# Routing half of the tokens inside attention, and the routed experts ahead of the shared one

**Profiler page.** The page is one execution under the profiler, slowest core; times in us unless marked ns, Lnnn a source line. Parts: engine busy times, 40 slices in busy tenths (PEclk is TensorE's granted clock), DMA queues, the critical chain, the costliest instruction groups (busy, mean ns, idle before and its releaser), DMA issues. The chain is left out here.

```text
span 1701.7 us, 27530 instructions
## 1 busy us (share of the span) xinstructions
PE 1461.5 (86%) x9262; PEld 843.8 (50%) x9263; DVE 1212.7 (71%) x2256; ACT 656.7 (39%) x1089; POOL 362.9 (21%) x537
## 2 busy tenths in 40 slices
PE   5999999999999999999999999999360989999600
PEld 3455544545455454545545455554150878667500
DVE  6867777776877877787786877767658557666852
ACT  4744444444444444444444444444260222111100
POOL 1100011010000100000010001000000777537475
PEclk9999999999999999999999999999685999999855
DMA  9100000000000000000000000000040225556422
GB/s 363 42 2 2 2 1 2 2 2 2 2 2 2 2 2 2 2 2 2 2 2 1 2 2 2 2 1 2 11 139 3 69 73 176 164 143 176 123 76 58
DMA packets 111642, 70.74 MB, mean 42 GB/s; under 512 B 32513, under 2 KB 103713, under 8 KB 111521
## 3 DMA queue, kind: packets, MB, share of 16 engines
q1 hardware_dynamic: 103184, 51.95, 10.4%
q0 software_dynamic: 8192, 16.79, 3.5%
q10 hardware_dynamic: 144, 0.39, 0.1%
HBM read 32.67 MB, written 35.65 MB: 40 GB/s over the span
## 5 line engine op out<-in xcount | busy, mean ns | idle before, releaser
L836 DVE TENSOR_REDUCE part_max<-ps_mx 128x2 f32<-128x256 f32 (+1 forms) x379 | 363.1, 958 | 207.5 <-PE ps_mx L402 134.5
L688 ACT ACTIVATE probs_t<-ps_st 128x1024 f32<-128x1024 f32 (+3 forms) x384 | 311.5, 811 | 400.5 <-PE ps_st L382 341.7
L305 POOL TENSOR_SCALAR_AFFINE_SELECT probs_t<-probs_t 128x256 f32<-128x256 f32 x256 | 111.2, 434 | 1081.9 <-ACT probs_t L688 1081.9
L427 PE MATMUL ps_o<-probs_t,v_two 128*64 128x512 f32 (+3 forms) x1536 | 330.8, 509 | 0.1
L906 DVE TENSOR_TENSOR sums<-sums,probs_t 128x1024 f32<-128x1024 f32 (+3 forms) x256 | 218.1, 852 | 17.1 <-POOL probs_t L305 16.6
L382 PE MATMUL ps_st<-q_hi,k_hi 64*128 64x512 f32 (+2 forms) x768 | 174.1, 450 | 1.4 <-DVE part_max L836 1.4
L382 PEld LDWEIGHTS ps_st<-q_hi,k_hi 64*128 64x128 f32 x768 | 71.6, 183 | 193.0 <-issue 152.3
L427 PEld LDWEIGHTS ps_o<-probs_t,v_two 128*64 128x64 f32 x1536 | 78.9, 135 | 142.8 <-issue 105.2
L1439 POOL DMA_INDIRECT sorted_h<-h,slot x128 | 122.8, 959 | 125.6 <-POOLq L1111 86.9
L1449 POOL DMA_INDIRECT fetched<-sorted_y,slot x128 | 123.0, 961 | 88.9 <-issue 38.4
L398 PE MATMUL ps_mx<-k_hi,q_hi 64*128 64x256 f32 (+1 forms) x758 | 134.3, 350 | 6.4 <-DVE part_max L836 4.3
(11 more groups left out here) (272 smaller groups left out, 2349.5 us busy)
## 6 DMA issues: line engine op xcount, KB each, us to landing
sorted_h<-zeros SPq DMA_DIRECT2D x24, 512.0 KB, 6.9
rows<-sorted_h SPq DMA_DIRECT2D x48, 256.0 KB
sorted_y<-y_rows SPq DMA_DIRECT2D x48, 256.0 KB
xs<-in_L_attn_x_BSE SPq DMA_DIRECT2D x4, 512.0 KB, 9.5
inv_row<-inv_parts SPq DMA_DIRECT2D x128, 4.0 KB
raw<-in_L_ffn_gate_w SPq DMA_DIRECT2D x8, 256.0 KB, 3.3
raw<-in_L_ffn_up_w SPq DMA_DIRECT2D x8, 256.0 KB, 3.8
raw<-in_L_ffn_down_w SPq DMA_DIRECT2D x8, 256.0 KB, 4.3
```

The source lines that it names most:

```text
L305: nc.gpsimd.affine_select(out=d, in_=d, compare_op=ALU.is_ge, fill=0.0, base=0, pattern=[[0, 2], [1, P]], channel_multiplier=-1).then_inc( ...
L427: last = mm(ps_o[cols, off:BANK], v_two[:, p // 2 % 2, kb, p % 2, cols], probs_t[:, u % RING, hd, off:BANK], start=(kb == 0), stop=(kb == ...
L688: nc.scalar.activation(probs_t[:, u % RING, :, off:BANK], ps_st[:, u % 2, :, off:BANK], ACT.Exp).then_inc(exp_done, 1)
L836: nc.vector.tensor_reduce(part_max[:, :, m], banks[:, :, 0:n], AX.X, ALU.max, negate=True).then_inc(max_done, 1)
```

**Old kernel.**

| what | value |
| --- | --- |
| measured, median of 3 runs | 1704.11 us (1701.81 to 1708.49) |
| the profiled execution | 1703.47 us, its span 1701.7 us |
| PE busy | 1461.5 us (86%), x9262 |
| DVE busy | 1212.7 us (71%), x2256 |
| ACT busy | 656.7 us (39%), x1089 |
| POOL busy | 362.9 us (21%), x537 |
| HBM over the span | 32.67 MB read, 35.65 MB written, 40 GB/s |

**Reference program.**

```python
h = layernorm(x) * (1 + ca) + sa                  # x: 4 x 1024 x 128; mod = silu(c) @ wmod gives sa, ca, ga, sb, cb, gb
q, k, v = h @ w_q, h @ w_k, h @ w_v               # 16 heads of 64
probs = softmax(causal_mask(q k^T / sqrt(64)))    # over 1024 keys
x = x + ga * ((probs v) @ w_o)
h = layernorm(x) * (1 + cb) + sb
logits = h @ router_w.T + router_bias             # 32 experts
topk_scores, topk_idx = top_k(softmax(logits), 4) # scores divided by their sum
expert_out[e] = (silu(h @ gate_w[e].T) * (h @ up_w[e].T)) @ down_w[e].T
out = sum over the 4 chosen of score * expert_out
out = out + (silu(h @ sgate_w.T) * (h @ sup_w.T)) @ sdown_w.T    # shared expert, 512 wide
x = x + gb * out
```

**Modification.** The tokens of part 0 (batches 0 and 1) are normalised, routed and numbered during passes 17 to 31 of attention: VectorE, ScalarE and TensorE get extra operations at fixed steps of the pipeline. GpSimd issues the 64 indirect scatters of part 0 between its mask operations, two or three a step, from step 9 of pass 29; what is not sent by the end of the pipeline follows. The routing stage still transposes all four batches and turns all expert weights, but computes logits and row numbers of part 1 alone, and begins with batches 2 and 3. The 64 scatters of part 1 are issued at the start of the experts block. There the routed experts run first and the shared expert after them. The sums of part 0 and of three of the four chunks of part 1 are interleaved with the shared expert's chunks, and the last chunk follows. TensorE loads one register with four expert numbers for every two pairs.

```diff
+STATS_PASS, ROOT_PASS, LOGIT_PASSES, ROUTE_PASS = 17, 18, (20, 26), 27
+SCATTER_AT = (ROUTE_PASS + 2) * STEPS + 9
...
+        weight, slot = sb("weight", [P, ALL, TOPK]), sb("slot", [P, ALL, TOPK], U32)
...
+    GROUPS, COUNTED, PLACED, SLOTS_DONE, NUMBERED, PAIRED = 59, 27, 36, 46, 49, 51
...
+    def count(self, nc, pe, bank):
...
+        nc.tensor.matmul(bank[:, 0:E], self.ones[:], self.earlier[:, PT, :], start=True, stop=True
...
+    def route(self, nc, dve, n, bank, placed, weight, slot, quad_experts):
...
+        elif n < self.COUNTED:
+            t = n - 11
+            last = v.tensor_tensor(self.earlier[:, t + 1, :], self.earlier[:, t, :], self.chosen[:, 0, t, :], ALU.add)
+        elif n == self.COUNTED:
+            dve.wait_ge(self.counts_full, 1)
+            last = v.tensor_tensor(self.over, bank[:, 0:E].unsqueeze(2).to_broadcast([P, E, PT]),
+                                   self.full_blocks[:].unsqueeze(1).to_broadcast([P, E, PT]), ALU.is_gt)
+        elif n == 28:
+            last = v.tensor_reduce(self.blocks[:], self.over, AX.X, ALU.add)
+        elif n == 29:
...
+        elif n == 51:
+            by_quad = self.pairs[:].rearrange("p (k r) -> p k r", r=2)
+            quads = slice(self.g * PART_BLOCKS // 4, (self.g + 1) * PART_BLOCKS // 4)
+            last = v.scalar_tensor_tensor(quad_experts[:, quads], by_quad[:, :, 1], float(E * E), by_quad[:, :, 0],
+                                          ALU.mult, ALU.add)
...
+                def scatter(count):
+                    for n in range(sent[0], min(sent[0] + count, PT * TOPK)):
+                        if n == 0:
+                            pool.wait_ge(zeros_in, 16 * PARTS * ZERO_DMAS)
+                            pool.wait_ge(h2_ready, 2)
+                            pool.wait_ge(part.steps, Part.SLOTS_DONE)
+                        t, j = n // TOPK, n % TOPK
+                        nc.gpsimd.indirect_dma_start(sorted_h[0], bass.IndirectOffsetOnAxis(ap=slot[:, t, j:j + 1], axis=0),
+                                                     h2[:, t, :], None).then_inc(scattered, 16)
+                        sent[0] = n + 1
...
+                        if it * STEPS + u >= SCATTER_AT:
+                            scatter(2 if kb >= CT * ch else 3)
...
+                        if i in (10, 11) and it in LOGIT_PASSES:
+                            turn_h2(LOGIT_PASSES.index(it), i - 10)
+                        if i == 10 and it == ROUTE_PASS + 1:
+                            part.count(nc, pe, ps_p)
+                        if i == 11 and it == ROUTE_PASS + 1:
+                            part.rank(nc, pe, ps_p[:])
...
+                def squares2(b, tiles):
+                    if 0 in tiles:
+                        wait(mean2_done, 2 * b + 2)
+                        wait(zeros_in, 16 * PARTS * ZERO_DMAS)
+                        wait(x_added, (b + 1) * CH)
+                    for t in tiles:
+                        at = b * TILES + t
+                        nc.scalar.activation(h2[:, at, :], xs[:, at, :], ACT.Square, bias=neg_mean[:, at:at + 1],
...
+                def h2_step(b, n):
+                    ts = slice(b * TILES, (b + 1) * TILES)
+                    each, to = [P, TILES, D], h2[:, b * TILES:(b + 1) * TILES, :]
+                    a, c, op = ((xs[:, ts, :], mean[1][:, ts].unsqueeze(2).to_broadcast(each), ALU.subtract),
+                                (to, rstd[1][:, ts].unsqueeze(2).to_broadcast(each), ALU.mult),
+                                (to, row(b, CB, TILES), ALU.mult),
+                                (to, row(b, SB, TILES), ALU.add))[n]
+                    if n == 0:
+                        wait(rstd_done, 2)
+                        wait(x_added, (B - 1) * CH * b)
+                    wait(h2_steps, b * 3 + n)
...
+                def routing_at(it, i):
+                    if it == ROUTE_PASS:
+                        return {0: range(0, 1), 2: range(1, 2), 4: range(2, 4), 5: range(4, 6), 6: range(6, 8),
+                                7: range(8, 11), 8: range(11, 15), 9: range(15, 19), 10: range(19, 23),
+                                11: range(23, Part.COUNTED)}.get(i, range(0))
+                    if it == ROUTE_PASS + 1:
+                        return range(Part.COUNTED, Part.COUNTED + 1) if i == 10 else range(0)
+                    if it == ROUTE_PASS + 2:
+                        return {0: range(28, 30), 1: range(30, 33), 2: range(33, 36), 3: range(36, 38), 4: range(38, 40),
+                                5: range(40, 42), 6: range(42, 44), 7: range(44, 46), 9: range(46, 48), 10: range(48, 49)
+                                }.get(i, range(0))
+                    if it == ROUTE_PASS + 3 and i == 11:
+                        return range(49, 52)
+                    if it == ROUTE_PASS + 4 and 2 < i < 10:
+                        return range(49 + i, 50 + i)
+                    return range(0)
...
+    ORDER = (2, 3, 0, 1)
...
+                for n in range(Part.GROUPS):
+                    if n == 3:
+                        low_rows(2, 0)
+                    if n == 10:
+                        low_rows(3, 1)
+                    part.route(nc, dve, n, ps_m, ps_m[:].rearrange("p (t e) -> p t e", e=E), weight, slot, quad_experts)
...
-                pool.wait_ge(zeros_in, 16 * PARTS * ZERO_DMAS)
-                for g in range(PARTS):
-                    for t in range(g * PT, (g + 1) * PT):
-                        for j in range(TOPK):
-                            nc.gpsimd.indirect_dma_start(sorted_h[g], bass.IndirectOffsetOnAxis(ap=slot[:, t, j:j + 1], axis=0),
-                                                         h[:, t, :], None).then_inc(scattered[g], 16)
+                for t in range(PT):
...
+                for t in range(PT):
+                    for j in range(TOPK):
+                        nc.gpsimd.indirect_dma_start(sorted_h[1], bass.IndirectOffsetOnAxis(ap=slot[:, PT + t, j:j + 1], axis=0),
+                                                     h[1][:, t, :], None).then_inc(scattered[1], 16)
...
-                def load_experts(q):
...
+                def load_experts(quad):
+                    return pe.value_load(quad_experts[0:1, bass.ds(quad, 1)], min_val=0, max_val=E ** 4 - 1)
+                def expert(four, k, r):
+                    e = four >> (E_BITS * (k % 2 * 2 + r)) if k % 2 + r > 0 else four
+                    if k % 2 + r < 2:
+                        e = e & (E - 1)
                     return bass.ds(e.with_bounds(min_val=0, max_val=E - 1), 1)
 
...
-                pe.wait_ge(y_added, TOPK * CHUNKS + 2)
...
                 body(BODIES - 1, False, True)
+                shared()
...
+                def combine(chunk, j):
+                    g, c = chunk // PART_CHUNKS, chunk % PART_CHUNKS
+                    if j == 0:
+                        dve.wait_ge(fetch_done[c], (g + 1) * (16 * CT * TOPK))
+                    if combined[0] > 0:
+                        dve.wait_ge(steps, combined[0])
+                    dve.wait_ge(y_added, added[0] + 2)
+                    for t in range(CT):
+                        at = chunk * CT + t
+                        if chunk not in begun:
+                            last = nc.vector.tensor_scalar(y[:, at, :], fetched[:, c * CT + t, j, :], weight[:, at, j:j + 1],
+                                                           None, ALU.mult)
                         else:
+                            last = nc.vector.scalar_tensor_tensor(y[:, at, :], fetched[:, c * CT + t, j, :],
+                                                                  weight[:, at, j:j + 1], y[:, at, :], ALU.mult, ALU.add)
+                    last.then_inc(steps, 1)
+                    begun.add(chunk)
+                    combined[0] += 1
+                    if j == TOPK - 1:
+                        dve.wait_ge(steps, combined[0])
+                        dve.sem_inc(summed, CT)
+                def add_shared(n, ch):
...
+                            add_shared(n, ch)
+                            at = n * CHUNKS + ch
+                            if at < 3 * TOPK:
+                                combine(1 + at // TOPK, at % TOPK)
+                            if SECOND_AT <= at < SECOND_AT + 3 * TOPK:
+                                combine(PART_CHUNKS + (at - SECOND_AT) // TOPK, (at - SECOND_AT) % TOPK)
+                            if n == TOPK - 1 and ch < CHUNKS - 1:
+                                close(ch)
+                    for j in range(TOPK):
+                        combine(CHUNKS - 1, j)
+                    close(CHUNKS - 1)
 
...
+                        if last and 14 <= k < 22 and k % 2 == 0:
+                            combine(0, k // 2 - 7)
...
-                with dve.Fori(0, PARTS) as g:
-                    for c in range(PART_CHUNKS):
-                        n = (g * PART_CHUNKS + c) * (TOPK + 1)
-                        tiles = bass.ds(g * PT + c * CT, CT)
```

(152 more changed lines are left out.)

607 lines of the change are left out of this document (328 added, 279 removed).

**After the run.** The edit saved 2.9% of the run time.

The changed kernel takes 1654.79 us (median of 4 runs, 1654.03 to 1656.63) against 1704.73 us: a ratio of 0.9707, 95% interval 0.9686 to 0.9728. It is about 50 us faster, half of the 98 us that were forecast, and above the upper end of the range, 1634.

A forecast was written before the change was run, and what follows sets the result against it. The prediction took TensorE to set attention's pace and a serial path to follow it: 1704 - 86 (scatter) - 38 (routing) - 2 (quads) + 28 (work added to attention) = 1606 us, range 1580 to 1634.

The forecast's parts named there:

- Scatter and shared expert off the path: Between attention and the routed experts: part 0's scatter leaves the serial path and the shared expert moves, saving about 86 us.
- Shared expert hidden behind the gathers: Behind the routed experts: the shared expert's 92 us and part 1's 82 us of gathers end about together; tail keeps 100 us.
- Half of the routing: Routing stage behind attention: numbering one part instead of two, with operations half as wide, takes 38 us off roughly 104.
- the first term that failed: Attention: added routing work and 64 scatters charged at 28 us, 10 for TensorE and 18 for stalls.
- the second step that failed: Routed experts: quads of expert numbers give perhaps 2 us; no other change to the stage was forecast.

**Why the prediction was right in direction and wrong in size.**

The kernel became 50 us faster because the wait for part 0's scatter and half of the routing left the serial path behind attention: from the first scatter of the experts block to the first transpose of the routed experts it is 6.0 us instead of 84.8, and from the end of attention to that scatter 68.2 instead of 101.6. Together that is 112 us. It lost 61 us of it again: attention ends 46 us later, and the routed experts take 15 us more.

**Scatter and shared expert off the path: right.** The prediction took 86 us off for the scatter; the trace shows 78.8. The wait had been 84.8 us, and 6.0 us remain between the barrier and the first transpose, in which the first rows are loaded: their loads are issued from 1332.31 us on, behind six loads of the shared expert's weights.

**Shared expert hidden behind the gathers: right.** The tail was to keep its 100 us, with 92 us for the shared expert's chunks. It takes 101.9 instead of 99.2, and TensorE and VectorE work on the chunks for 92 us of it (1551.98 to 1644.1). With the shared expert left out of the changed kernel, in one run, the tail took 95.5 us and the kernel 1645.8: the stage that stood for 85 us costs 6.4.

**Half of the routing: right.** Forecast 38 us, measured 33.4.

**Attention: the first term that failed, in its size.** The prediction charged 28 us for the added work, 10 for TensorE and 18 for stalls. It is 46.1. With the 64 scatters left out, attention ended 24.8 us earlier and the kernel took 1631.6 us, so the scatters cost about 24 us and the routing work the other 21. The prediction knew that GpSimd would be full over the last 27 steps and that masks could be late, and it gave that no price of its own. In steps without a mask three scatters are queued, so that 14 of them, at 1.26 us a call and some longer, stand ahead of the next mask, which then starts 18.8 us after the one before. TensorE waits up to 5.74 us for such a mask, and its granted clock then falls from 1.00 to 0.50 of full speed, from 2.4 to 1.2 GHz. In attention's last 112 us, against 89 without the scatters, TensorE is idle 16.7 us longer and takes 6.3 us longer for the same work. The prediction had no term for the clock. That the calls and not their transfers hold the masks back is read from the rows; no run parted them.

**Routed experts: the second step that failed.** The prediction took the stage as unchanged but for 2 us, from loading four expert numbers at once (quads) and not two (pairs). It is 14.8 us longer. Two effects were missed, and they hide each other. In the kernel before, the routed experts' loop came behind the shared expert's, whose last function was also Silu. Now it comes first, behind the routing's Exp, and its body holds a table load: 48 loads of 1283 ns. With one Silu ahead of the loop these loads were gone, the kernel took 1628.4 us instead of 1654.8, and the stage, from first to last Silu, 183.1 us instead of 207.6. The loads cost 26 us. And the quads are worth much more than 2 us: with the Silu ahead and one load of expert numbers for each pair of blocks again, placed as in the kernel before, the kernel took 1644.2 us, 16 us more. From first to last Silu the stage took 194.1 us before, 198.6 in the new order with pairs and no loads in the loop, 183.1 with quads, and 207.6 with quads and the loads.

The Trainium skill gives the load as 1283 ns (ScalarE activation tables: per-element evaluation and per-set limits, What a function is on this engine), and the trace agrees to the nanosecond. The same page, in Table sets in the compiler and the runtime, says that the back end places the loads block by block. If a loop's body is such a block, the trace agrees: the load stands in each of 48 turns, although the function never changes there. The Trainium skill also puts a switch at about 2.66 us, the load and a drain of about 1380 ns (ScalarE: Activation LUTs, What ACT_TABLE_LOAD costs). Here the load from 1400.94 to 1402.22 us is followed by the Silu at 1402.23, and a load of the kernel before starts at 1340.32, 0.02 us after an activation ended. There is no room for such a drain on either side, and the measurement decides.

One load took 1.28 us, but removing 48 of them gave 26.4 us, 0.55 us each; the rest was hidden. What reached TensorE was its wait for the gated product behind the Silu, 23.3 us over the stage, and 0.4 us without the loads.

The forecast missed by 49 us: 18 in attention, 17 in the routed experts, and 14 in the three other stretches together, 7 of them in the 6 us before the first rows are there and the 1 us by which that wait was overrated.

**What to carry to other kernels.**

When loops change places, ask what each engine's state is at their door: a loop of one activation function needs that function's table active when it is entered, or it may pay the load in every turn; one activation ahead of it gave 26 us here. Work that is hung onto a queue beside a critical chain is priced by how much of it is queued ahead of the next operation that something waits for, not by the queue's free time: 64 calls cost 24 us, with up to 14 of them ahead of one mask, and the waits also lowered TensorE's clock. Follow each stretch of the path by itself; a total that comes out at half may hold several large terms of either sign.

**What the hardware showed that was not expected.**

A load of expert numbers into a register of TensorE's queue was dearer than thought: 48 fewer, with none left between the two gate and up matmuls of a pair, gave 15.8 us (1644.16 less 1628.38), 0.33 us each. Number and place were changed together. The loads show as a longer mean of the matmuls around them, 406 against 385 ns, and as 8.4 us of issue idle time.

The indirect scatters took 1109 ns a call in attention and 958 ns in the experts block. Most calls in attention took about 0.96 us too. Single ones took up to 2.00 us, most of these directly behind a mask, but not all: the one at 1182.37, with eight scatters ahead of it, took 1.75 us. Why was not tried.

TensorE's granted clock was 1.00 while it was busy 9.83 us of 10, 0.69 over the 10 us with the 5.74 us wait, and 0.50 from there to the end of attention. The same four matmuls took 1.03 us ahead of that wait and 1.97 us behind it.
